# A decoder layer on one core: expert arrays cleared in pieces, mask tiles turned through another bank, the last norm begun earlier

**Profile.** One profiled execution on the slowest core, in us unless ns is written; L12 is line 12 of the kernel. 1 busy time (PEld: TensorE's weight loads), 2 busy tenths in 40 slices (PEclk: granted clock), 3 DMA queues, 4 the chain that ended last, 5 costly groups with the idle time before them and its releaser, 6 DMA issues. The chain is left out here.

```text
span 2101.6 us, 28244 instructions
## 1 busy us (share of the span) xinstructions
PE 1732.8 (82%) x9608; PEld 823.0 (39%) x9608; DVE 1396.3 (66%) x2929; ACT 1156.4 (55%) x1596; POOL 774.7 (37%) x518
## 2 busy tenths in 40 slices
PE   6889778876888888888888678999999996099994
PEld 4556522222322232223221344433333325088883
DVE  5232478977899989998997658888888833211113
ACT  2221126876878887888888225656666671022220
POOL 3046243664567666765662441111001000611110
PEclk9999968998999999999999779999999997599997
DMA  4966253374423342233210141111010002135654
GB/s 156 113 189 257 88 153 110 86 175 143 113 71 80 92 114 64 80 101 96 73 55 1 53 143 54 38 36 34 19 36 10 1 1 87 60 120 189 206 171 152
DMA packets 145297, 200.68 MB, mean 95 GB/s; under 512 B 15517, under 2 KB 117286, under 8 KB 145166
## 3 DMA queue, kind: packets, MB, share of 16 engines
q1 hardware_dynamic: 142094, 193.63, 32.3%
q0 software_dynamic: 3072, 5.40, 0.7%
HBM read 157.74 MB, written 43.92 MB: 96 GB/s over the span
## 5 line engine op out<-in xcount | busy, mean ns | idle before, releaser
L818 DVE CUSTOM_DVE_ANT_0 pS<-pS,k_mem 128x800 f32<-128x800 f32 (+1 forms) x512 | 500.5, 1006 | 87.0 <-PE pS L635 64.6
L771 ACT ACTIVATE probsT_mem<-probsT_mem 128x1024 f32<-128x1024 f32 (+1 forms) x416 | 435.8, 1051 | 30.0 <-DVE probsT_mem L841 28.1
L687 PE MATMUL pV<-probsT_mem,v_aug 128*17 128x512 f32 (+4 forms) x2944 | 368.3, 572 | 2.0 <-ACT probsT_mem L771 1.8
L635 PE MATMUL pS<-k_mem,qm_mem 115*128 115x512 bf16 (+2 forms) x1024 | 277.9, 355 | 101.1 <-DVE xnT L818 87.2
L760 ACT ACTIVATE probsT_mem<-pS 128x1024 f32<-128x1024 f32 (+3 forms) x320 | 273.2, 896 | 150.1 <-PE pS L661 80.2
L971 POOL TENSOR_TENSOR probsT_mem<-probsT_mem,x_mem 128x1024 f32<-128x1024 f32 x120 | 283.5, 2363 | 160.5 <-ACT probsT_mem L758 156.0
L758 ACT ACTIVATE probsT_mem<-pM 128x512 f32<-128x512 f32 (+1 forms) x390 | 232.2, 596 | 88.5 <-PE pM L661 76.0
L971 POOL TENSOR_TENSOR probsT_mem<-probsT_mem,xnT 128x1024 f32<-128x1024 f32 (+1 forms) x75 | 177.1, 2362 | 124.8 <-ACT probsT_mem L758 121.0
L635 PEld LDWEIGHTS pS<-k_mem,qm_mem 115*128 115x128 bf16 x1024 | 67.6, 99 | 369.3 <-DVE xnT L818 233.8
L821 DVE TENSOR_REDUCE x_mem<-pT 128x1 f32<-128x512 f32 x253 | 166.2, 683 | 23.1 <-PE pT L635 22.7
L661 PE MATMUL pS<-qm_mem,k_mem 115*128 115x512 bf16 (+3 forms) x640 | 176.4, 349 | 2.6 <-ACT probsT_mem L760 1.1
(11 more groups left out here) (226 smaller groups left out, 2533.3 us busy)
## 6 DMA issues: line engine op xcount, KB each, us to landing
k_mem<-in_L_ffn_fc_w SPq DMA_DIRECT2D x32, 1024.0 KB, 7.8
k_mem<-mask SPq DMA_DIRECT2D x64, 400.5 KB, 3.2
k_mem<-mask SPq DMA_DIRECT2D x64, 400.0 KB, 3.2
k_mem<-in_mask_1x1xSxS_fk SPq DMA_DIRECT2D x16, 800.5 KB, 4.4
mask<-k_mem SPq DMA_DIRECT2D x16, 800.5 KB, 4.0
xnT<-mask SPq DMA_DIRECT2D x48, 256.0 KB, 3.4
qm_mem<-cq_parts SPq DMA_DIRECT2D x112, 64.0 KB, 3.2
k_mem<-fk_parts SPq DMA_DIRECT2D x112, 64.0 KB, 2.3
```

The costliest lines, as they stand in the source:

```text
L635: mm = pe.matmul(y_bank(st, k)[:, at:end], st.q[0:CROWS, n % 3, r, tq * P:(tq + 1) * P], st.keys[0:CROWS, GH * g + r, start + at:start + e ...
L687: mm = pe.matmul(pV[r * OW:r * OW + VW, off:QB], v_aug[0:rows, kt, GH * g + r, :], st.probs_of[0:rows, what % 4, r, off:QB], start=kt == 0 ...
L771: act.activation(out, out, ACT.Exp, scale=-1.0).then_inc(st.probs, 1)
L818: dve.tensor_tensor_reduce(scores, scores, mask, 1.0, FAR, ALU.add, ALU.min, out)\
```

**Timings so far.**

| stretch, us | what runs | VectorE busy | ScalarE busy | TensorE busy | granted clock | DMA, GB/s |
|---|---|---|---|---|---|---|
| 440 to 460 | B, no turns | 19.93 | 17.18 | 17.58 | 1.00 | 210 |
| 460 to 480 | B, no turns | 2.14 | 4.30 | 3.44 | 0.71 | 327 |
| 480 to 500 | B, no turns | 15.54 | 13.13 | 15.29 | 0.77 | 92 |
| 540 to 560 | B, turns | 16.21 | 17.70 | 16.36 | 1.00 | 109 |
| 640 to 660 | B, no turns | 18.60 | 18.14 | 17.24 | 1.00 | 62 |
| 740 to 760 | B, turns | 15.60 | 17.93 | 15.95 | 1.00 | 116 |
| 960 to 980 | B, turns | 15.98 | 17.49 | 15.94 | 1.00 | 78 |
| 1160 to 1180 | norms after B | 13.95 | 0.00 | 7.08 | 0.67 | 20 |

**Task.**

```python
def _L0_xattn_ref(v, k, q, mask, Wq, bq, Wk, bk, Wv, bv, Wo, bo):   # 16 heads of 16
    logits = jnp.einsum('bhqd,bhkd->bhqk', qh, kh) / sqrt(16) + mask * -1e9
    attn = jax.nn.softmax(logits, axis=-1)
    out = jnp.einsum('bhqk,bhkd->bhqd', attn, vh)
    return out @ Wo + bo

def _L0_ffn_ref(hidden_states, ...):
    x = layer_norm(hidden_states, ln1_w, ln1_b)
    q, k, v = (x @ q_w + q_b) / 4, x @ k_w + k_b, x @ v_w + v_b      # 16 heads of 16
    ctx = causal_attention(q, k, v)
    hidden = hidden_states + (ctx @ o_w + o_b)
    xt = layer_norm(hidden, ln2_w, ln2_b)
    # two experts of 16 for each token, at most 256 tokens for one expert;
    # gelu(xin @ fc1_w + fc1_b) @ fc2_w + fc2_b, times 0.8, weighted by the two gates
    return hidden + moe_out

x = x + _L0_attn_ref(_layernorm(x), Wk, Wq, Wv)
x = x + _L0_xattn_ref(ctx_1024, ctx_1024, _layernorm(x), mask, ...)
x = x + _L0_ffn_ref(_layernorm(x), ...)
```

**Change tried.** It has three parts. (1) The two arrays of the experts (`slots_in`, `y_rows`) are cleared by 16 DMAs of 512 rows, one in every third slot of stage B, and not by two of 4096 rows at one point. (2) A mask tile is turned through `pM`, between chunks 0 and 2 of its slot, and in such a slot the exponentials of the first two heads stand ahead of chunk 2. One tile more is turned before the first slot. (3) The norm ahead of stage C (`norms[3]`) works in two halves: rows and tiles 0 to 7 get their reciprocal deviation in the last block of stage B, are normalised and turned around the last heads of stage B, and the third block norm is moved ahead of the last projection. The projections of keys and queries for C are taken in the order of columns, the first four of 16 ahead of the second half of the norm. For that, `s_rest` lies in `probsT_mem` and not in `x_mem`, and the clearing of C's query rows by GpSimd stands behind the splits.

```diff
-        s_rest = x_mem[:, 1, :].rearrange("p (r t) -> p r t", r=SB)
+        s_rest = probsT_mem[:, 0:SB * BANK].rearrange("p (r t) -> p r t", r=SB)
...
-        for kind in ("cq", "fk", "fq"):
+        for kinds in (["cq"], ["fk", "fq"]):
             for c, w in chunks(S):
-                split_items += [(kind, h, c, w) for h in range(2)]
+                split_items += [(kind, h, c, w) for kind in kinds for h in range(2)]
...
+        def ffn_rstd(pool, tiles, n):
...
+            pool.tensor_scalar(rstd[:, at], meanvar[:, at, 1], EPS, None, ALU.add).then_inc(ln.eps, 1)
+            pool.wait_ge(ln.eps, n)
+            pool.tensor_tensor(rstd[:, at], rstd[:, at], half_neg[:, 0:1].to_broadcast([P, len(tiles)]), ALU.pow).then_inc(ln.rstd, 1)
...
+        def early_turn(dve, p):
+            dve.wait_ge(xT_done, 16 + p + 1)
+            for b in range(2):
+                ins = dve.tensor_scalar(xnT[:, b, p * D:(p + 1) * D], pT[:, p % 2, b * D:(b + 1) * D],
+                                        vec("ln1_w", b), vec("ln1_b", b), ALU.mult, ALU.add)
+            ins.then_inc(xT_ready, 1)
...
             def steps(self, slot):
...
-                if self.turn_in(slot) is not None:
-                    yield "turn", self.turn_in(slot)
+                if self.masked and slot == self.first[-2] + 1:
+                    yield "early_rstd", None
                 if self.masked and slot:
                     yield "probs", (slot - 1, 1)
                 yield from (("score", item) for item in self.quarter(slot, 1))
                 yield "chunk", 1
+                if self.turn_in(slot) is not None:
+                    yield "turn", self.turn_in(slot)
+                    yield "probs", (slot - 1, 0)
                 yield from (("score", item) for item in self.quarter(slot, 2))
                 if self.masked and not self.last_block(slot):
                     yield "chunk", 2
-                if self.masked and slot:
+                if self.masked and slot and self.turn_in(slot) is None:
                     yield "probs", (slot - 1, 0)
...
+                if self.masked:
+                    yield self.chunks, "early_norm", None
+                    for p in range(2):
+                        yield self.chunks, "early_turn", p
                 yield self.chunks, "heads", last
+                if self.masked:
+                    for p in range(2, 4):
+                        yield self.chunks, "early_turn", p
                 yield self.chunks, "headsT", last
+                if self.masked:
+                    yield self.chunks, "norm", last - NG
...
                 if kind == "turn":
...
-                    k = y_claim(pe, st, y)
+                    copies = st.turn_count(st.turn_slot(what), what)[1] - 1
+                    if copies:
+                        pe.wait_ge(st.copied, copies)
                     for tq in range(TQ):
-                        mm = pe.transpose(y_bank(st, k)[0:rows, tq * P:(tq + 1) * P], mask_stage[:, what % 2, tq, 0:rows],
+                        mm = pe.transpose(pM[0:rows, tq * P:(tq + 1) * P], mask_stage[:, what % 2, tq, 0:rows],
                                           ident[:, :])
...
-                    act.activation(mask_turned(kt)[0:rows, :], y_bank(st, k)[0:rows, 0:QB], ACT.Copy)\
-                       .then_inc(st.y_free[k % st.units], 1)
+                    act.wait_ge(st.scores, st.turn_count(st.turn_slot(what), what)[0])
+                    act.activation(mask_turned(kt)[0:rows, :], pM[0:rows, :], ACT.Copy).then_inc(st.copied, 1)
...
+                if kind == "values" and what >= 2 * KC and (what - 2 * KC) % 3 == 1 and (what - 2 * KC) // 3 < 16:
+                    i = (what - 2 * KC) // 3
+                    rows = slots_in if i < 8 else y_rows[1:Y_ROWS, :]
...
+                    sp.dma_start(rows.rearrange("(p s) d -> p s d", p=P)[:, i % 8 * 4:i % 8 * 4 + 4, :],
+                                 empty_slot[:, 0:width].unsqueeze(1).to_broadcast([P, 4, width])).then_inc(zero_out, 16)
                 if kind == "values" and what == 2 * KC:
...
-                    sp.dma_start(slots_in.rearrange("(p s) d -> p s d", p=P),
-                                 empty_slot.unsqueeze(1).to_broadcast([P, SLOTS // P, D + 1])).then_inc(zero_out, 16)
-                    sp.dma_start(y_rows[1:Y_ROWS, :].rearrange("(p s) d -> p s d", p=P),
-                                 empty_slot[:, 0:D].unsqueeze(1).to_broadcast([P, 2 * SECOND // P, D]))\
-                      .then_inc(zero_out, 16)
...
@@ gpsimd
-            pool_rstd(pool, 3, 2)
-            pool.wait_ge(norms[3].rstd, 1)
+            pool_split(pool, split_range["f"][:2])
+            ffn_rstd(pool, range(8, NT), 2)
+            pool_split(pool, split_range["f"][2:4])
...
             heads_clear(pool, C)
             pool.wait_ge(C.minus_one, 1)
+            pool_split(pool, split_range["f"][4:])
+            pool.wait_ge(part_last, 32)
             queries_clear(pool, C)
             pool.wait_ge(C.shift_clear, 3)
-            pool_split(pool, split_range["f"])
@@ tensor
-            pe_turn(pe, 2, 3, xn)
+            for p in range(TQ):
+                wait_freed(pe, B, "project", (len(BLOCKS) - 1, p))
+            pe.wait_ge(xT_ready, 20)
+            pe_split(pe, split_range["f"][:4])
+            pe.wait_ge(part_full, 20)
+            pe_turn(pe, 2, 3, xn, range(4, NT // 2))
             pe.wait_ge(xT_ready, 24)
-            pe_split(pe, split_range["f"])
+            pe_split(pe, split_range["f"][4:])
@@ vector
-            dve_norm(dve, 3, h_sb, xn)
-            dve_turn(dve, 2, "ln1_w", "ln1_b")
-            dve_split(dve, split_range["f"])
+            dve_split(dve, split_range["f"][:2])
+            block_norm(dve, 3)
+            ffn_aggregate(dve, range(8, NT))
+            dve_split(dve, split_range["f"][2:4])
+            ffn_norm(dve, range(8, NT), 2)
+            dve_turn(dve, 2, "ln1_w", "ln1_b", range(4, NT // 2))
+            dve_split(dve, split_range["f"][4:])
```

More of the change, by code:

```diff
@@ L307, in pool_rstd, with pe_turn @@
             pool.tensor_tensor(rstd[:, :], rstd[:, :], half_neg[:, 0:1].to_broadcast([P, NT]), ALU.pow).then_inc(ln.rstd, 1)
-        def pe_turn(pe, n, ln_n, xn):
-            for p in range(NT // 2):
+        def ffn_rstd(pool, tiles, n):
+            ln = norms[3]
+            at = slice(tiles[0], tiles[-1] + 1)
+            pool.wait_ge(ln.aggr, tiles[-1] + 1)
+            pool.wait_ge(norms[2].xn, tiles[-1] + 1)
+            pool.tensor_scalar(rstd[:, at], meanvar[:, at, 1], EPS, None, ALU.add).then_inc(ln.eps, 1)
+            pool.wait_ge(ln.eps, n)
+            pool.tensor_tensor(rstd[:, at], rstd[:, at], half_neg[:, 0:1].to_broadcast([P, len(tiles)]), ALU.pow).then_inc(ln.rstd, 1)
+        def pe_turn(pe, n, ln_n, xn, pairs=range(NT // 2)):
+            for p in pairs:
                 pe.wait_ge(norms[ln_n].xn, 2 * p + 2)
@@ L321, in pe_turn, with ffn_aggregate, ffn_norm, dve_turn @@
                 mm.then_inc(xT_done, 1)
-        def dve_turn(dve, n, weight=None, bias=None):
-            for p in range(NT // 2):
+        def early_turn(dve, p):
[4 more added lines that the diff above has]
+            ins.then_inc(xT_ready, 1)
+        def ffn_aggregate(dve, tiles):
+            ln = norms[3]
+            for t in tiles:
+                dve.wait_ge(ln.stat, t + 1)
+                dve.bn_aggr(meanvar[:, t, :], stat6[:, t, :]).then_inc(ln.aggr, 1)
+        def ffn_norm(dve, tiles, n):
+            ln = norms[3]
+            dve.wait_ge(ln.rstd, n)
+            for t in tiles:
+                dve.tensor_scalar(xn[:, t, :], h_sb[:, t, :], meanvar[:, t, 0:1], rstd[:, t:t + 1],
+                                  ALU.subtract, ALU.mult).then_inc(ln.xn, 1)
+        def dve_turn(dve, n, weight=None, bias=None, pairs=range(NT // 2)):
+            for p in pairs:
                 k = NT // 2 * n + p
@@ L394, in __init__ @@
                 self.pieces_of = [(t, 1) for t in range(TQ)] if self.masked else [(0, 2), (2, 2)]
-                self.y_num = {"score": 1, "turn": 1, "shifts": GH // self.unit_banks, "heads": 1,
+                self.y_num = {"score": 1, "turn": 0, "shifts": GH // self.unit_banks, "heads": 1,
                               "headsT": 2 // self.unit_banks, "project": 1, "first_pair": 1}
@@ L477, in turn_in @@
             def turn_in(self, slot):
-                if self.masked and slot < KC - 2:
+                if self.masked and 0 < slot < KC - 2:
                     return slot + 2
@@ L492, in last_block, with turns_before, turn_count, turn_slot @@
                 return self.masked and slot >= self.first[-2]
+            def turns_before(self, slot, part=0):
+                if not self.masked:
+                    return 0
+                return 3 + sum(self.turn_in(s) is not None for s in range(slot + (part == 2)))
             def scores_count(self, slot, part):
                 over = max(0, slot - self.first[-2]) if self.masked else 0
```

(96 more changed lines are left out.)

**Estimate beforehand.** The prediction took cross attention to be bound by VectorE, disturbed by the clearing, the turns and the norm. It summed 2101.6 - 20 - 3 - 11 = 2067.6 us and predicted 2068 us, between 2054 and 2083.

**Effect.** New time over old: 0.9859, so faster.

The launch took 2071.1 us (median of 4 runs, 2069.27 to 2074.08) against 2100.88 us before on the same chip (4 runs, 2099.58 to 2102.33): a ratio of 0.9859, with a 95% interval of 0.9842 to 0.9877.

The account below looks back on a forecast made before the run.

Parts of the forecast that it names:

- three terms: Gains forecast in cross attention and right behind it: clearing 20 us, turns 3 us, norm 11 us.
- The clearing, 20 us forecast: Cross attention: two clearing DMAs hold up a mask load, VectorE waits 19.4 us; 16 spread pieces take 20 us off.
- pieces of 2 us: Clearing: each of 16 pieces takes about 2 us, estimated at 327 GB/s, which the double-buffered mask loads cover.
- The turns, 3 us of gain forecast: Turn slots of cross attention: turns leave two units free, VectorE's wait changes its place; 3 us off over 52 turns.
- from 4.3 to 4.2 us: Turn slot: some 4.2 us with overlaps after the change, against 56.0 over 13, or 4.3, before.
- ScalarE's gap behind the copy of chunk 2: Turn slot: behind that copy nothing covers the next chunk 0, about 0.5 us more.
- The forecast's 3.9 us of copies and exponentials: Turn slot: ScalarE needs three copies of 0.596 and two exponentials of 1.051 us, 3.9 us.
- The norm, 11 us of gain forecast: Behind cross attention: normalising, turned copies and projections stand in series; working in halves takes 11 us off.
- two terms of 6 and 7 us: Norm: half of normalising and turned copies moves into idle time, 6 us; a quarter of projections overlaps, 7 us.
- What the extra work gives back: Norm: the split ahead of the last block norm and extra transposes ahead of the last heads cost about 2 us.
- The way to a slower kernel: Turn slots: pM's three groups stretch them from 4.3 to 5.1 us, 42 us over 52, ending at 2109; slower 0.03.

**Why the prediction came true, and where a step failed.**

The change made the kernel 29 us faster, and the main cause is the clearing of the experts' arrays: with the clearing in 16 spread pieces alone, the kernel took 2082.2 us where it took 2105.40 us before on that chip. The prediction had 2068 us, between 2054 and 2083, against a measured 2071.1 us; of its three terms two held and one had the wrong sign. The miss of some 6 us in that term lies well inside a range of 29 us, so the time alone does not show it.

**The clearing, 20 us forecast.** The interval that held it fell from 69.18 to 48.41 us with the clearing alone, 20.8 us, of which 19.4 us is VectorE's one wait for a mask load. The forecast said that the two transfers hold up a mask load for which VectorE waits, and that pieces of 2 us would be covered. The pieces took 6.0 and 4.7 us to land (the page's medians for the two arrays), two to three times the estimate, and VectorE still waited for no mask load. The traces say how the two transfers did it. SyncE issues the mask loads too, and it stood from 443.4 to 473.8 us mostly in issuing the second transfer (12.1 us) and the first weight load behind it (16.2 us), so the next mask load left 30 us late, at 473.9 us. With the same 16 pieces issued in a row at that point the wait was 19.6 us and the time that of before, within 0.2% (2103.3 against 2106.03 us). So the spreading brought the gain and not the size of the transfers. (In the spread kernel the weights also leave ahead of the first piece; that order alone was not tried.) With the two transfers whole but 130 us apart, the second cost no wait at all and the first, with the weights behind it, 13.0 us; there the mask load had been issued at 461.56 us and VectorE went on 14.4 us later, where a mask load lands in 3.2 us by the median of the page. So a load was late in two ways here, by its issue and by what was ahead of it in the queue. The Trainium skill, "DMA: Bandwidth & Descriptors", section "Queues, rings and completion order", says that SyncE owns one row of rings and that each DMA engine takes the descriptors of a ring in order; the trace agrees, with a load of 400 KB for which VectorE waited until 14.4 us after its issue, behind the rest of 4.1 MB.

**The turns, 3 us of gain forecast: this step failed.** They cost 3 to 4 us. The forecast let VectorE's waits for scores fall, as the turns leave the two units of the bank `pS` for the bank `pM`, and had a slot with a turn go from 4.3 to 4.2 us. Those waits rose from 57.8 to 62.8 us in all, and the slot came out at 4.28 us. Two figures were wrong. The 4.3 us of before was a block's 56.0 us over 13 slots, and this includes the slots in which the shifts and the heads are done as well; six turn slots of before, between these two copies of chunk 0 by ScalarE, took 4.04 us each:

```profile
724.06 0.60 ACT L758 ACTIVATE probsT_mem<-pM 128x512 f32<-128x512 f32 x1 [1.60 <-PE pM L661]
...
748.30 0.60 ACT L758 ACTIVATE probsT_mem<-pM 128x512 f32<-128x512 f32 x1
```

And ScalarE's gap behind the copy of chunk 2, put at 0.5 us, was 0.76 us. (The forecast's 3.9 us of copies and exponentials and 0.5 us of gap make 4.4 us; the overlaps that brought it to 4.2 us have no row.) So each of the three later blocks with turns went from 56.0 to 57.8 us, 5.4 us in all, of which the blocks ahead of the second and the third gave 0.6 us each back and the first block of the stage 0.9 us (68.75 us against 69.63, with the granted clock at 0.90 against 0.82 in its first 15 us). With the second part of the change alone undone, and so the turns back in `pS`, all three blocks returned to 55.98 to 56.00 us.

What costs the time is TensorE's order in a loop through both engines. TensorE waits 0.42 to 0.77 us for ScalarE's copy of the turn before it can write chunk 2 into the same bank, then makes the values (1.05 us) and mostly a score, and only then the next chunk 0, for which ScalarE waits 0.76 us. With the values moved ahead of chunk 2 this gap fell to 0.54 us, the blocks with turns to 56.3 to 56.5 us, and VectorE's waits for scores to 52.9 us, below those of before. The Trainium skill, "PSUM — Partial Sum Buffer", section "Engine vs sequencer instructions", states that matmuls start and complete in program order; the trace agrees, as chunk 0 is made behind the 1.05 us of values, and ScalarE's wait for it is shorter once they are moved.

In that order the turns through `pM` no longer cost anything: against the kernel with the turns back in `pS`, the three blocks with turns took 1.1 us more in all, but the three blocks ahead of them 2.1 us less, a gain of 1 us, and the first block 1.6 us less, of which a part may be the clock (0.88 against 0.81 in its first 15 us). The whole launches, 2067.8 against 2071.0 us on one chip, point the same way, though their 95% intervals just overlap. So a third use of the bank was not by itself what cost the time; the place of the values was. With the exponentials put back into their old order a block with turns took 58.27 us and a turn slot 4.27 us, as after, so their move is not the cause.

**The norm, 11 us of gain forecast.** From the last heads to the first score of the next stage 89.55 us became 75.73 us, 13.8 us less, and the last two blocks of cross attention took 1.3 us more: 12.5 us net. (In the three other runs with the early norm the first figure was 76.9 to 77.4 us, so the net lies between 10.8 and 12.5 us.) The two terms of 6 and 7 us are there almost as forecast: 6.1 us less until the last part of the projections starts, and 6.9 us less in that part (22.56 us against 29.43). What the extra work gives back was 1.3 us and not 2. By the times of whole launches the norm is worth about 10 us, the step from a ratio of 0.9893 (clearing alone) to 0.9844 (clearing and norm).

In sum, by VectorE's normalisations of the heads: 19.8 us off in the interval of the clearing (20.8 us and the 0.6 us that every block ahead of one with turns gave back, less 1.6 us for a fall of the granted clock), 12.5 us of the norm off, 3.4 us of the turns on, 1.2 us on in two blocks in which the clock fell, 0.2 us off ahead of the stage and 1.4 us off from stage C on, which is inside the 5 us by which that part differs from run to run, leave 29.3 us, as the spans differ. The way to a slower kernel that the prediction had named, a turn slot of 5.1 us, was the right place with the wrong size: the slot grew by 0.24 us and not by 0.8. (Its 2109 us also left the 3 us of gain in; without them it is 2112 us.)

**What to carry to other kernels.**

Look at the issuing engine's own queue, not only at the transfers: a big transfer that nobody waits for can hold the next small one that somebody does wait for, and what helped here was room between the pieces and not their size alone. Compare a slot's pitch from the same instruction to itself, in slots of the same kind, before you set a new chain against it; an average over a block has other things in it. When one accumulator bank gets a third use in a round, look at what the matmul engine does between freeing the copying engine and feeding it again: here the same three uses cost 3 to 4 us with 1.05 us of other matmuls standing there, and nothing with these moved.

**What the runs showed of the hardware that was not expected.**

The two transfers of 4.1 MB, both out of one row that is repeated, did not take the same time. With the two some 130 us apart, the first, with rows of 1028 bytes to an array of such rows, landed 28.6 us after its issue, with weights and mask loads behind it (24.0 us in the kernel before, with the second right behind it), and with rows of 1024 bytes the second after 15.7 us, with little else under way. A part of the difference may be the rows and a part the neighbours; in the kernel after a piece of the first array landed after 6.0 us and one of the second after 4.7 us (medians of 8). Which of the two it is was not tried.

TensorE's granted clock fell from 1.00 to 0.50 for some 3 us in stretches of cross attention with no long wait, at different places in different runs. In the kernel after it did so three times, the first time behind block 2, in a stretch in which TensorE had been busy for 1.18 and 1.56 us of the 2 us before (windows of 2 us: busy time of TensorE, weight loads, VectorE, ScalarE and GpSimd, granted clock, DMA share, GB/s):

```profile
472.00:474.00 2.00, 1.56 (x6) 0.46 (x5) 1.88 (x3) 1.98 (x3) 0.00 (x0) 0.74 0.00 0
474.00:476.00 2.00, 2.00 (x9) 0.15 (x8) 1.23 (x3) 1.58 (x3) 0.88 (x1) 0.50 0.32 34
476.00:478.00 2.00, 1.73 (x12) 0.69 (x9) 1.14 (x3) 0.97 (x2) 1.48 (x1) 0.91 0.96 329
```

That block took 49.41 us, and 47.82 us in the kernel with the exponentials in their old order, where the clock did not fall there; so 1.6 us go with this fall. With the two others go 0.7 and 0.8 us by the same comparison (56.54 and 56.63 us against 55.80). The run with the turns put back had one around 1104 to 1106 us, in the last two blocks, which took 69.87 us there and 67.76 us after: 2.1 us. So differences of 1 or 2 us can be read from single blocks without a fall, and not from whole launches.
